# Two-layer attention network on one core: layer 0 with its softmax sums in four groups of 32 columns and an earlier gate grid

## The chip, the core and the metric

One core of a Trainium2 chip runs the whole program in one launch. The engines named here are TensorE (PE), VectorE (DVE), ScalarE (ACT), GpSimd (POOL) and SyncE (SP, which here only issues transfers). The metric is the device time of the program in microseconds.

## What is computed

Input and output are 8 images of 512 channels and 32 x 32 positions (N = 1024). Layer 0 gates each image by a 7 x 7 mask per head and by a weight per channel, and runs self-attention with 8 heads of 64 channels, a residual and a layer norm over the channels. Layer 1 is another attention with two 1 x 1 convolutions. Only layer 0 matters here:

```python
sp = jnp.einsum('bchw,nc->bnhw', x, Wsp) + bsp[None, :, None, None]
mg = _adaptive_avg_pool2d(jax.nn.sigmoid(sp), GH, GW)
mg = (mg > 0.5).astype(x.dtype)
mask = mg[..., ih[:, None], iw[None, :]]
pooled = x.mean(axis=(2, 3))
cw = jax.nn.sigmoid(jax.nn.relu(pooled @ Wse1.T + bse1) @ Wse2.T + bse2)
xf = (x * cw[:, :, None, None]).reshape(B, C, N).transpose(0, 2, 1)
# Q, K, V: 8 heads of xf @ W.T + b
scores = jnp.einsum('bhnd,bhmd->bhnm', Q, K) / d ** 0.5
bias = (1.0 - mf[:, :, :, None] * mf[:, :, None, :]) * NEG
w = jax.nn.softmax(scores + bias, axis=-1)
attn = jnp.einsum('bhnm,bhmd->bhnd', w, V).transpose(0, 2, 1, 3).reshape(B, N, C)
attn = attn @ Wo.T + bo
y = _layernorm(xf + attn, gamma, beta)
```

## The kernel before

Each engine has one long stream of instructions, written by hand, and semaphores between the streams. Layer 0 is a pipeline over images. A body of 32 steps (s = 0 to 31) works on one image's attention; it is written once for the first image ("first"), once as a loop of six passes ("full"), and once for the end ("last"). Two heads make a pair; u = s // 8 is the pair and t = s % 8 the tile of 128 keys. In `step`, PE computes the scores of the tile (`scores`, into `ps_t`), the search scores of the next pair (`search`, into `ps_s`: DVE takes their maxima with `nmax`), one unit of projection work between them (`filler`: queries and keys "qk", values "v", output projection "wo") and the weighing of the values by the exponentials (`weigh`, into `ps_o`). The table `SEARCH` says which search tiles stand in which of a step's three places; `QK_AT`, `V_AT`, `WO_AT`, `MEAN_AT`, `VAR_AT` say which unit stands in which step. Units share two PSUM banks `ps_f` in turn (`BANK`, `BEFORE`); a unit waits until the one that had its bank before is evicted. ACT computes the exponentials of the scores (`prob`), POOL adds them up over the tiles (`collect`, into `zacc`), and after the last tile PE adds up `zacc` over partitions with a matrix of ones (`sums`, four matmuls of 128 x 64, each head's sum repeated in 64 partitions). ACT copies the sums out (`keep_sums`, `zc`) and takes exp(-ln) of them (`invert`, `zi`), DVE refines the inverse by one Newton step (`refine`, two operations), multiplies the pair's output by it (`divide`), and ACT places the result in `attn`. `refine` and `divide` stand in step t = 7 of the next pair.

While one image is attended, the image before it gets its output projection, residual and layer norm (mean by `mean`, variance by `variance`, both by a matmul with `mean_w` on sums that POOL makes in `tot` and `ssq`), and the image two ahead gets its gates: the spatial gate by PE in step 6 (`spatial`), then four transfers that lay the gate out as a grid (`spread_gate`, step 8), `cell_rows` and `cell_mask` on DVE (steps 8 and 9), and 28 transfers of the mask (`store_mask`, step 10). Inverse standard deviation: DVE multiplies the variance from PSUM into `ssq` (`root`, the step after `VAR_AT`), ACT takes its root, POOL multiplies.

All transfers are issued by SP in the order in which they are written in its `step`. SP, too, waits in order: a transfer that waits for a semaphore holds all those written behind it.

In the tail, after the loop, the last image's eight residuals are scaled on ACT, its last pair is inverted and placed, and `tail_project` does the output projection on PE.

## Time and profile before

| quantity | before |
|---|---|
| median of three runs | 4149.65 us (4144.41 to 4151.71) |
| the profiled execution | 4148.3 us |
| its span in the trace | 4146.3 us |
| PE busy | 3754.6 us (91% of the span) |
| DVE busy | 2350.6 us (57%) |
| ACT busy | 1965.8 us (47%) |
| POOL busy | 1782.4 us (43%) |
| first image of layer 0 | 274.5 us |
| six full images | 1835.8 us, 306.0 each |
| last image and tail | 256.5 and 80.7 us |
| layer 1 | 1572.8 us |

The profile is one execution on the chip. The span is the time from its first to its last instruction; the execution's own time is 2.0 us longer. Engines run side by side, so the busy times overlap, and a wait of an engine that nobody waits for costs nothing. In the rows below, "L1090" is line 1090 of the kernel before, "x4" a count, and "[3.74 <-DVE ssq]" the idle time of the engine ahead of that instruction with what ended it. Steps of the fourth image, from its start at 1010.85 us, are quoted as examples; the loop's other images repeat them.

### The profile page before, as it was taken

To read this page: it belongs to the slowest core of one execution; us is meant where nothing else is said; L and a number is where in the kernel's file an instruction comes from. 1 tells how busy PE (TensorE), PEld (TensorE's weight loads), DVE (VectorE), ACT (ScalarE), POOL (GpSimd) and SP (SyncE) were. 2 spreads that over 40 slices of the span, in tenths; PEclk is the share of its full clock that TensorE was granted. 3 is DMA by queue.
4 is the path that set the end of the run, shared out by engine and by line. 5 is a ranking of instruction groups with operands and counts; after the bars stand their busy time and mean duration, and the time that the engine had idled before them with its cause. 6 is when DMAs were issued, how large, how long until landed. Compare 5 with 4: busy or idle time off the path is not lost. (4 is left out here: it accounts for less than half of the span.)

```text
span 4146.3 us, 49550 instructions
## 1 busy us (share of the span) xinstructions
PE 3754.6 (91%) x14816; PEld 2162.4 (52%) x14816; DVE 2350.6 (57%) x2876; ACT 1965.8 (47%) x2783; POOL 1782.4 (43%) x935
## 2 busy tenths in 40 slices
PE   4889899899899899899899974899999999999997
PEld 3545455455455455455456431445555555555554
DVE  4454554554563553553554531567686777768676
ACT  1234344344344344344344443357575665657564
POOL 0455475476575466565466684013031312213030
PEclk7999999999999999999999997899999999999999
DMA  6344424434434434433433312325463635455452
GB/s 213 94 125 138 128 81 147 128 94 134 131 105 119 135 106 116 134 113 111 132 123 113 91 56 73 82 77 159 125 205 88 203 99 177 117 154 170 118 159 82
DMA packets 241685, 513.62 MB, mean 124 GB/s; under 512 B 45008, under 2 KB 50768, under 8 KB 239344
## 3 DMA queue, kind: packets, MB, share of 16 engines
q1 hardware_dynamic: 239344, 509.51, 40.9%
q8 instruction: 145, 2.38, 0.2%
q14 instruction: 148, 1.21, 0.1%
q10 hardware_dynamic: 2048, 0.53, 0.1%
HBM read 326.65 MB, written 115.34 MB: 107 GB/s over the span
## 5 line engine op out<-in xcount | busy, mean ns | idle before, releaser
L1262 POOL TENSOR_TENSOR zacc<-zacc,prob 128x1024 f32<-128x1024 f32 x448 | 1084.6, 2426 | 637.3 <-ACT prob L808 637.2
L1090 DVE TENSOR_REDUCE nmax<-ps_s 128x1 f32<-128x1024 f32 x512 | 626.5, 1224 | 811.4 <-PE ps_s L632 809.2
L808 ACT ACTIVATE prob<-ps_t 128x1024 f32<-128x1024 f32 x512 | 524.3, 1024 | 1178.2 <-PE ps_t L614 619.3
L1804 ACT ACTIVATE prob<-ps_s,nmax 128x1024 f32<-128x1024 f32 x512 | 569.1, 1112 | 505.7 <-DVE nmax L1933 501.4
L1933 DVE TENSOR_REDUCE nmax<-ps_s 128x1 f32<-128x1024 f32 x512 | 602.3, 1218 | 229.9 <-PE ps_s L1635 215.0
L648 PE MATMUL ps_o<-prob,vt 128*64 128x512 f32 x2048 | 510.4, 620 | 1.1 <-ACT prob L808 1.1
L1647 PE MATMUL ps_o<-prob,vs 128*64 128x512 f32 x2048 | 499.9, 609 | 5.1 <-DVE vs L1944 4.4
L613 PE MATMUL ps_t<-qa,ka 128*128 128x512 f32 x1024 | 456.3, 446 | 36.7 <-ACT prob L808 26.7
L632 PE MATMUL ps_s<-ka,qa 128*128 128x512 f32 x1024 | 361.3, 434 | 134.5 <-DVE nmax L1090 96.7
L614 PE MATMUL ps_t<-qb,kb 70*128 70x512 f32 x1024 | 412.4, 403 | 0.0
L520 PE MATMUL ps_f<-x0h,wqk 128*128 128x512 f32 x960 | 354.3, 410 | 20.7 <-DVE ssq L1120 13.1
L632 PEld LDWEIGHTS ps_s<-ka,qa 128*128 128x128 f32 x1024 | 177.6, 193 | 323.3 <-DVE nmax L1090 246.4
L2114 POOL TENSOR_TENSOR al<-stage,ah 128x1024 fp32r<-128x1024 f32 x32 | 76.2, 2380 | 600.8 <-ACT ah L1852 600.8
L613 PEld LDWEIGHTS ps_t<-qa,ka 128*128 128x128 f32 x1024 | 196.8, 192 | 238.4 <-issue 153.1
L1635 PE MATMUL ps_s<-qs,ks 128*128 128x512 f32 x1024 | 285.5, 397 | 27.7 <-ACT prob L1804 19.9
L1259 POOL TENSOR_TENSOR zacc<-prob,ones 128x1024 f32<-128x1024 f32 x64 | 120.5, 1894 | 329.1 <-PE ps_s L656 198.2
L648 PEld LDWEIGHTS ps_o<-prob,vt 128*64 128x64 f32 x2048 | 127.9, 140 | 255.1 <-issue 239.7
L1647 PEld LDWEIGHTS ps_o<-prob,vs 128*64 128x64 f32 x2048 | 124.8, 136 | 245.2 <-issue 222.8
L1635 PEld LDWEIGHTS ps_s<-qs,ks 128*128 128x128 f32 x1024 | 189.0, 189 | 97.0 <-ACT prob L1804 45.9
L520 PEld LDWEIGHTS ps_f<-x0h,wqk 128*128 128x128 f32 x960 | 185.5, 193 | 77.0 <-DVE ssq L1120 15.7
L614 PEld LDWEIGHTS ps_t<-qb,kb 70*128 70x128 f32 x1024 | 197.7, 193 | 47.9 <-issue 13.4
L565 PE MATMUL ps_f<-attn,wo 128*128 128x512 f32 x448 | 221.3, 618 | 0.0
(218 smaller groups left out, 5462.9 us busy)
## 6 DMA issues: line engine op xcount, KB each, us to landing
wm<-split_weights SPq DMA_DIRECT2D x114, 512.0 KB, 4.2
split_queries_keys<-sh SPq DMA_DIRECT2D x128, 256.0 KB, 2.0
split_queries_keys<-sl SPq DMA_DIRECT2D x128, 256.0 KB, 2.2
wqk<-split_qk_weights SPq DMA_DIRECT2D x60, 512.0 KB, 4.3
xraw<-in_x SPq DMA_DIRECT2D x8, 2048.0 KB, 7.7
qa<-split_queries_keys SPq DMA_DIRECT2D x64, 256.0 KB
ka<-split_queries_keys SPq DMA_DIRECT2D x64, 256.0 KB
qb<-split_queries_keys SPq DMA_DIRECT2D x64, 256.0 KB
```

The costliest lines, as they stand in the source:

```text
L520: mm = pe.matmul(dst, w, m, start=c == 0 and n == 0, stop=c == CC - 1 and n == 2)
L613: pe.matmul(halves(ps_t, g), ka[v][j][:, own], halves(qa[v][j], g), start=True, stop=False)
L614: mm = pe.matmul(halves(ps_t, g), kb[j][0:D + 6, own], halves(qb[v][j][0:D + 6, :], g), start=False, stop=True)
L632: mm = pe.matmul(halves(ps_s, g), qa[v][j][:, own], halves(ka[v][j], g), start=True, stop=True)
L648: mm = pe.matmul(halves(ps_o[D * j:D * j + D], g), vt[:, t, u * P + D * j:u * P + D * j + D], halves(prob[SLOT[2 * s + j]], g), start=t == ...
L808: act.activation(prob[SLOT[i]][:], ps_t[:], ACT.Exp).then_inc(exp_ok, 1)
L1090: dve.tensor_reduce(nmax[:, at:at + 1], ps_s[:], AX_X, ALU.max, negate=True).then_inc(max_ok, 1)
L1262: pool.tensor_tensor(zacc[j][:], zacc[j][:], prob[SLOT[2 * s + j]][:], ALU.add).then_inc(zacc_ok, 1)
L1635: mm = pe.matmul(halves(ps_s[j], g), ks[j][:, t * P:(t + 1) * P], halves(qs[u % 2][j], g), start=True, stop=True)
L1647: mm = pe.matmul(halves(ps_o[D * j:D * j + D], g), vs[:, t % 2, j, :], halves(prob[SLOT[2 * s + j]], g), start=t == 0, stop=t == NT - 1)
L1804: act.activation(prob[SLOT[i + j]][:], ps_s[j][:], ACT.Exp, bias=nmax[:, n:n + 1], accum_out=zsum[:, n:n + 1]).then_inc(exp_ok, 1)
L1933: dve.tensor_reduce(nmax[:, n:n + 1], ps_s[j][:], AX_X, ALU.max, negate=True).then_inc(max_ok, 1)
```

## The change

Seven things are changed, all in layer 0.

1. `sums` writes four groups of 32 partitions, one for each head and half of the columns (`ps_s[:, 0:512]`); `keep_sums`, `invert` and `refine` then work on 128 x 512 instead of 128 x 1024 (`zc`, the new `zq`). Eight transfers of 32 x 512 each (`spread_inverse`, step t = 4 of the next pair) lay the refined inverse out in `zi` for `divide`, which stays at t = 7 and waits for them. `refine` moves to t = 2.
2. `spread_gate` moves from step 8 to step 7, ahead of the residual load; `cell_rows` to 9, `cell_mask` to 10, `store_mask` to 11.
3. The mean of the second half moves to step 17, the variances to 18 and 24, with the squares and sums of squares around them; the normalisations and finishes go one per step.
4. The variance is copied out of PSUM by ACT (`root_of`, which also frees the bank), and POOL does the multiplication that DVE did.
5. `SEARCH` for t = 2 is `(2, 3, None)` instead of `(None, 2, 3)`; the spatial gate's unit stands after the first half of the filler and is not counted in the turn of the banks; in step 0 ACT does the exponentials before it evicts the last value unit.
6. In step t = 0 SP loads the next pair's first operands before it stores queries and keys. `store_y` moves from 22 and 27 to 25 and 31, and one weight load from 23 to 26.
7. The last image's residual gets a buffer of its own (`y_last`), is loaded in step 9 of the last body and scaled in steps 25 to 28.

```diff
-        zc = sb("zc", [P, N])
+        zc = sb("zc", [P, HALF])
+        zq = sb("zq", [P, HALF])
...
-        MEAN_AT, VAR_AT = (13, 18), (17, 22)
+        MEAN_AT, VAR_AT = (13, 17), (18, 24)
...
-        SEARCH = {1: (None, 0, 1), 2: (None, 2, 3), 3: (4, 5, 6), 4: (7, 8, 9), 5: (10, 11, 12), 6: (13, 14, 15)}
+        SEARCH = {1: (None, 0, 1), 2: (2, 3, None), 3: (4, 5, 6), 4: (7, 8, 9), 5: (10, 11, 12), 6: (13, 14, 15)}
...
-                bank = (count + len(order)) % 2
+                bank = count % 2
...
+                count += unit[0] != "sp"
...
+                def spread_inverse(it):
+                    sp.wait_ge(zn_ok, it * 2 + 2)
+                    for n in range(4):
+                        j, g = n // 2, n % 2
+                        for to in range(2):
+                            sp.dma_start(halves(zi[D * j + DQ * to:D * j + DQ * to + DQ, :], g),
+                                         zq[DQ * n:DQ * n + DQ, :]).then_inc(zi_in, 16)
...
                     if t == 0 and not (kind == "first" and s == 0):
                         wait(sp, t_ps, mb * 2 * S + 2 * S + 2 * s)
                         load_second_keys(u, 1)
+                    if t == 0 and not late:
+                        first_operands(kind, mb, s)
...
+                    if t == 4 and not (kind == "first" and u == 0):
+                        spread_inverse(it - 1)
...
+                    if kind != "last" and s == 7:
+                        spread_gate(mb + 2)
+                    if kind == "last" and s == 9:
+                        for g in range(NH):
+                            sp.wait_ge(res_in[g], B * 16 - 16)
+                            sp.wait_ge(qk_ps, B * 16)
+                            load_residual(B - 1, g)
...
-                        for g, at in enumerate((22, 27)):
+                        for g, at in enumerate((25, 31)):
...
-                        if s == 8:
-                            spread_gate(mb + 2)
-                        if s == 10:
+                        if s == 11:
                             store_mask(mb + 2)
...
-                        wait(pe, rv_ok, mb * NH + n + 1)
+                        wait(pe, rc_ok, mb * NH + n + 1)
...
                     pe.wait_ge(zacc_ok, it * TILES + TILES)
-                    for g in range(NH):
-                        for j in range(2):
-                            mm = pe.matmul(halves(ps_s[D * j:D * j + D], g), ones[:], halves(zacc[j], g),
-                                           start=True, stop=True)
+                    for n in range(4):
+                        mm = pe.matmul(ps_s[DQ * n:DQ * n + DQ, 0:HALF], ones[:, 0:DQ], halves(zacc[n // 2], n % 2),
+                                       start=True, stop=True)
...
-                    act.activation(zi[:], zc[:], ACT.Ln).then_inc(ze_ok, 1)
+                    act.activation(zq[:], zc[:], ACT.Ln).then_inc(ze_ok, 1)
...
+                def root_of(mb, g, src):
+
+                    act.wait_ge(lv_ps, mb * NH + g + 1)
+                    act.activation(sq[0][:], src, ACT.Identity, bias=eps[:]).then_inc(rc_ok, 1)
...
-                    if prev:
+                    if prev and s:
                         evict(kind, mb, prev)
                     exps(mb, s, 0)
+                    if prev and not s:
+                        evict(kind, mb, prev)
...
+                    if kind == "last" and s - 25 in range(CC):
+                        for k in range(2 * (s - 25), 2 * (s - 25) + 2):
+                            residual(B - 1, k)
...
                 for s in range(S):
                     step("last", B - 2, s)
-                for k in range(UNITS):
-                    residual(B - 1, k)
...
-                    dve.tensor_tensor(zc[:], zc[:], zi[:], ALU.mult).then_inc(zn_ok, 1)
+                    dve.tensor_tensor(zc[:], zc[:], zq[:], ALU.mult).then_inc(zn_ok, 1)
...
-                    dve.wait_ge(zn_ok, it * 2 + 2)
+                    dve.wait_ge(zi_in, it * 128 + 128)
...
-                def root(mb, g, src):
-                    n = mb * NH + g
-                    dve.wait_ge(re_ok, n * 3 + 3)
-                    dve.scalar_tensor_tensor(ssq[:], src, eps[:], ssq[:], ALU.add, ALU.mult).then_inc(rv_ok, 1)
...
+                    if t == 2 and behind:
+                        refine(it - 1)
                     if t == NT - 1 and behind:
-                        refine(it - 1)
                         divide(it - 1)
...
-                        if s == 8:
+                        if s == 9:
                             cell_rows(b)
-                        if s == 9:
+                        if s == 10:
                             cell_mask(b)
...
+                def root_of(mb, g):
+                    n = mb * NH + g
+                    pool.wait_ge(rc_ok, n + 1)
+                    pool.wait_ge(re_ok, n * 3 + 3)
+                    pool.tensor_tensor(ssq[:], ssq[:], sq[0][:], ALU.mult).then_inc(rv_ok, 1)
```

What stands where, at the places that matter. On SP in a full image, steps 6 and 7, before (`yt<-in_x` is the residual load, `kb<-` the second keys):

```order
L304 DMA split_queries_keys<-sh 128x512
L304 DMA split_queries_keys<-sl 128x512
L377 REGISTER_ALU
L285 ISA
L285 DMA yt<-in_x 128x4x512
L265 REGISTER_ALU
L332 DMA kb<-split_queries_keys 4x512
L333 DMA kb<-split_queries_keys 64x512
L332 DMA kb<-split_queries_keys 4x512
L333 DMA kb<-split_queries_keys 64x512
```

and in the same place now:

```order
L277 REGISTER_ALU
L319 DMA split_queries_keys<-sh 128x512
L319 DMA split_queries_keys<-sl 128x512
L277 REGISTER_ALU
L361 DMA grid<-gate 8x256 x4
L300 ISA
L300 DMA yt<-in_x 128x4x512
L277 REGISTER_ALU
L347 DMA kb<-split_queries_keys 4x512
L348 DMA kb<-split_queries_keys 64x512
L347 DMA kb<-split_queries_keys 4x512
```

The four grid transfers now stand right ahead of the residual load; before, they stood behind the loads of x that end step 8.

On DVE in steps 7 to 9, before (`stage` is the division, `rows<-grid` is `cell_rows`, `yt<-ps_f,yt` adds an output projection to the residual):

```order
L1109 TENSOR_TENSOR stage<-stage,zi 128x1024
L1069 REGISTER_ALU
L1071 SCALAR_TENSOR_TENSOR sl<-ps_f,vecs,sh 128x512
L1021 TENSOR_TENSOR sez<-ps_s,vecs 128x4
L1032 ISA
L1035 TENSOR_REDUCE rows<-grid 8x32 x7
L1007 REGISTER_ALU
L1039 TENSOR_SCALAR rows<-rows 8x4x32
L1039 TENSOR_SCALAR rows<-rows 8x3x32
L1007 REGISTER_ALU
L1081 ISA
L1083 TENSOR_TENSOR yt<-ps_f,yt 128x512
```

and in step 9 now (`nmax` are the search reductions):

```order
L1081 RECIPROCAL cw_new<-sez 128x4
L1138 ISA
L277 REGISTER_ALU
L1142 TENSOR_REDUCE nmax<-ps_s 128x1
L1138 REGISTER_ALU
L1142 TENSOR_REDUCE nmax<-ps_s 128x1
L1084 ISA
L1087 TENSOR_REDUCE rows<-grid 8x32 x7
L1059 REGISTER_ALU
L1091 TENSOR_SCALAR rows<-rows 8x4x32
L1091 TENSOR_SCALAR rows<-rows 8x3x32
L1059 REGISTER_ALU
```

The use of the grid has moved behind the two search reductions of step 9; before, an addition and those reductions stood behind it.

On DVE in steps 9 and 10, before (`cells<-rows` begins `cell_mask`):

```order
L1086 ISA
L265 REGISTER_ALU
L1090 TENSOR_REDUCE nmax<-ps_s 128x1
L1086 REGISTER_ALU
L1090 TENSOR_REDUCE nmax<-ps_s 128x1
L1044 TENSOR_REDUCE cells<-rows 8x7 x7
L1007 REGISTER_ALU
L1048 TENSOR_SCALAR cells<-cells 8x7x4
```

and in step 10 now (`zc<-zc,zq` and `zq<-zc,zq` are `refine`):

```order
L1142 TENSOR_REDUCE nmax<-ps_s 128x1
L1153 ISA
L1154 TENSOR_TENSOR zc<-zc,zq 128x512
L1155 REGISTER_ALU
L1156 SCALAR_TENSOR_TENSOR zq<-zc,zq 128x512
L1096 TENSOR_REDUCE cells<-rows 8x7 x7
L1059 REGISTER_ALU
L1100 TENSOR_SCALAR cells<-cells 8x7x4
L1100 TENSOR_SCALAR cells<-cells 8x7x3
L1059 REGISTER_ALU
```

The refinement of the pair before now stands between a search reduction and the cell mask, and the cell mask comes behind the reductions of step 10 instead of those of step 9.

## Rows read from the trace of the kernel before

**Rows 1.** Windows view: us, busy us of PE, PEld, DVE, ACT, POOL, clock, DMA share, GB/s
```profile
1010.90:1315.00 304.10, 277.27 (x1084) 158.81 (x1084) 153.99 (x160) 128.31 (x158) 183.30 (x90) 0.96 0.40 121
```

**Rows 2.** What PE waited for, six full images: us in total, times, longest
```profile
PE ps_s L632 <- DVE nmax L1090: 75.2, 30, 12.3
PE ps_s L632 <- DMA ka<-mask_rows: 25.4, 12, 3.2
PE ps_f L585 <- DVE ssq L1120: 22.5, 6, 3.7
PE ps_f L520 <- DVE ssq L1120: 13.1, 6, 2.2
PE ps_f L520 <- ACT vt L800: 10.9, 5, 2.8
PE ps_f L520 <- DVE sl L1074: 6.1, 6, 1.0
...
PE ps_t L613 <- DMA qb<-nrow: 2.7, 1, 2.7
```

**Rows 3.** Windows view, steps 9, 10, 18 and 23 of the fourth image
```profile
1091.60:1115.90 24.30, 10.47 (x31) 4.62 (x30) 5.06 (x13) 5.67 (x6) 8.43 (x4) 0.71 0.76 218
1115.85:1125.46 9.61, 9.61 (x30) 5.01 (x29) 7.48 (x22) 3.34 (x4) 4.85 (x3) 0.86 0.03 3
...
1187.30:1202.30 15.00, 11.26 (x35) 6.30 (x34) 6.34 (x8) 6.10 (x9) 4.62 (x3) 0.77 0.20 70
...
1237.50:1248.40 10.90, 8.70 (x31) 4.54 (x29) 8.47 (x8) 3.91 (x7) 4.01 (x3) 0.84 0.46 157
```

**Rows 4.** Timeline of DVE, fourth image: start, us, engine, line, out<-in [idle before]
```profile
1036.40 1.22 DVE L1090 TENSOR_REDUCE nmax<-ps_s 128x1 f32<-128x1024 f32 x1 [4.58 <-PE ps_s L632]
...
1079.83 1.16 DVE L1102 TENSOR_TENSOR zc<-zc,zi 128x1024 f32<-128x1024 f32 x1
...
1109.41 2.54 DVE L1035 TENSOR_REDUCE rows<-grid 8x32 f32<-8x160 f32 x7 [23.14 <-DMA grid<-gate]
...
1118.40 2.87 DVE L1053 COPY wide<-cells 8x35 f32<-8x35 f32 x7
```

**Rows 5.** Timeline of SP's queue, fourth image, steps 7 to 12
```profile
1080.07 0.68 SPq L285 DMA_DIRECT2D yt<-in_x  x1
...
1097.91 2.80 SPq L338 DMA_DIRECT2D grid<-gate  x4
...
1122.10 14.66 SPq L344 DMA_DIRECT2D mask_rows<-wide  x28
```

**Rows 6.** Groups by form in layer 0: xcount | busy us, mean ns | idle before
```profile
L1262 POOL TENSOR_TENSOR zacc<-zacc,prob 128x1024 f32<-128x1024 f32 x448 | 1084.6, 2426 | 637.3 <-ACT prob L808 637.2
...
L1102 DVE TENSOR_TENSOR zc<-zc,zi 128x1024 f32<-128x1024 f32 x31 | 62.0, 1999 | 11.4 <-ACT zi L837 11.4
L656 PE MATMUL ps_s<-zacc,ones 128*64 128x512 f32 x248 | 60.9, 612 | 0.0
...
L481 PE MATMUL ps_f<-xraw,wsp 128*32 128x256 f32 x256 | 17.0, 411 | 9.6 <-DMA xraw<-in_x 9.6
```

**Rows 7.** Timeline of POOL, fourth image, steps 16 and 17
```profile
1178.43 1.89 POOL L1259 TENSOR_TENSOR zacc<-prob,ones 128x1024 f32<-128x1024 f32 x1 [1.55 <-PE ps_s L656]
1180.29 1.29 POOL L1273 TENSOR_TENSOR tot<-tot,yt 128x512 f32<-128x512 f32 x1
```

**Rows 8.** Timeline of PE, fourth image, step 3
```profile
1042.65 0.63 PE L632 MATMUL ps_s<-ka,qa 128*128 128x512 f32 x2
```

**Rows 9.** What PE waited for, first image
```profile
PE ps_s L632 <- DVE nmax L1090: 8.0, 5, 6.4
```

**Rows 10.** Timelines of PE and ACT at the end of layer 0
```profile
2497.49 7.11 PE L732 MATMUL ps_f<-attn,wo 128*128 128x512 f32 x12 [4.73 <-ACT attn L841]
...
2490.66 5.73 ACT L848 ACTIVATE yt<-yt,vecs,cw_old 128x512 f32<-128x512 f32 x8
```

More of the change, by code:

```diff
@@ L220, in layer0 @@
         for kind in KINDS:
-            order = [unit for s in range(S) for unit in (extra_unit(kind, s), main_unit(kind, s)) if unit]
+            order = []
+            for s in range(S):
+                both = [unit for unit in (extra_unit(kind, s), main_unit(kind, s)) if unit]
+                order += both[::-1] if ("sp", 0) in both else both
             had = [("v", 2), ("v", 3)]
             BANK[kind, ("v", 3)] = 1
-            for count, unit in enumerate(order):
-                bank = (count + len(order)) % 2
+            count = 0
+            for unit in order:
+                bank = count % 2
                 BANK[kind, unit], BEFORE[kind, unit] = bank, had[bank]
                 had[bank] = unit
+                count += unit[0] != "sp"
+            assert count % 2 == 0
         for count, unit in enumerate([("sp", 0)] + PRE_UNITS):
@@ L345, in store_mask, with first_operands @@
                                          wide[:, r, i:i + 1, :].broadcast_to([HEADS, hi - lo, W])).then_inc(mask_out, 16)
+                def first_operands(kind, mb, s):
+                    u = s // NT
+                    nxt = (u + 1) % PAIRS
+                    if ahead(kind, u):
+                        if kind == "first" and s == 0:
+                            sp.wait_ge(ones_ok, 2)
+                        for i in range(2):
+                            sp.wait_ge(qd_out[i], mb * 64 * PAIRS + 64 * (PAIRS + u + 2) + 1)
+                        load_first_operands(mb + 1 + (u + 1) // PAIRS, nxt, mb * 448 + 1344 if nxt == 0 else None)
+                        load_second_queries(nxt)
                 def step(kind, mb, s):
@@ L350, in step @@
                     nxt = (u + 1) % PAIRS
+                    prev = evicted(kind, s)
+                    late = kind == "first" and s <= NT
                     if t == 0 and not (kind == "first" and s == 0):
@@ L360, in step @@
                             load_wqk(q // 4 + 1, q // 2 % 2)
[L361 to L367 removed]
+                    if t == 0 and late:
+                        first_operands(kind, mb, s)
+                    if t == 4 and not (kind == "first" and u == 0):
+                        spread_inverse(it - 1)
                     if t == 4 and ahead(kind, u):
@@ L592, in extra @@
                     unit = extra_unit(kind, s)
-                    if unit and unit[0] == "sp":
-                        spatial(kind, mb)
-                    elif unit:
+                    if unit and unit[0] != "sp":
                         free(kind, mb, unit)
@@ L1136, in step @@
                         gate_chunks(b)
-                    if normal and s - 1 in VAR_AT:
-                        root(mb, VAR_AT.index(s - 1), ps_f[BANK[kind, ("lv", VAR_AT.index(s - 1))]][:])
                     if prepare and s == SPATIAL_AT + 1:
@@ L1244, in _ @@
                             center(B - 1, g, TAIL_PS[g])
-                for g in range(NH):
-                    root(B - 1, g, TAIL_PS[2 + g])
             @block.gpsimd
```

99 lines of the change are left out of this document (52 added, 47 removed).

## The prediction

> **What bounds the kernel now.** I read the windows by image first, then what TensorE (PE) waits for, then the windows of the steps where it waits, then the other engines around those steps. Layer 0 is a strip of eight images of 32 steps, and only it is edited. One full image takes 304.1 us, of which PE is busy 277.3 [rows 1]; VectorE (DVE) and ScalarE (ACT) are busy half of it or less and GpSimd (POOL) 183, so PE sets the pace and an edit pays only by what it takes from PE's waits, from its slow clock, or from its work. In the six full images the six largest waits that the change touches add up to 75.2 + 25.4 + 22.5 + 13.1 + 10.9 + 6.1 = 153.2 us [rows 2], 25.5 per image. The largest sits in step 9: its window is 24.30 us with 10.47 of PE work [rows 3], because DVE stands 23.14 us in front of its first reduction of the grid, waiting for a transfer [rows 4]. Of PE's 24.30 - 10.47 = 13.8 idle in that step some 2.9 are a wait for mask rows (3.2 the longest [rows 2]) and 10.9 one for a search reduction that is queued on DVE behind the grid (12.3 the longest). The granted clock shows a second loss: 0.71, 0.86, 0.77 and 0.84 of full speed in steps 9, 10, 18 and 23 [rows 3], all right behind the long waits. As (1 - clock) x PE's busy time that is 0.14 x 9.61 = 1.3 in step 10, 0.23 x 11.26 = 2.6 in step 18 and 0.16 x 8.70 = 1.4 in step 23; for step 9, where most of the low mean falls into idle time, I take 1.4 as in step 23. Together 6.7 per image.
>
> **What the change takes away, per full image.**
> *The grid.* The four grid transfers stand behind four 512 KB loads of x on SyncE's (SP's) queue, and were issued at 1097.91 [rows 5]; DVE got them at 1109.41 [rows 4], 8.7 us after their 2.80 us of issue. The change puts them ahead of the residual load that was issued at 1080.07 [rows 5], in step 7, and moves DVE's use of them from step 8 to step 9. Even with the same 8.7 us they land near 1080.1 + 2.8 + 8.7 = 1091.6, where step 9 begins, and DVE now does two searches of that step before it asks for them. So the 10.9 us go.
> *Behind the grid.* Every later load shifts by 2.8 us, but the operands of the next pair now go before the stores and weights of step 8, and gain about that back. What PE waits for mask rows in steps 9 and 25 (25.4 / 6 = 4.2 per image [rows 2]) I expect to fall to 1.0.
> *The variance.* PE waits 22.5 + 13.1 = 35.6 [rows 2] for DVE's multiplication, which holds the PSUM bank until the root is there. ACT now copies the bank out; an activation of that size is 5.73 / 8 = 0.72 us on ACT [rows 10]. POOL does the multiplication, 1.3 to 1.9 us by the two-operand additions of the same size, one of them 1.29 [rows 7], off PE's path. 5.9 per image go; 0.6 comes back at step 23, where DVE's eviction order still lets a filler wait a little.
> *V at step 0 and the query eviction.* 10.9 and 6.1 [rows 2], 2.8 per image: the bank that the first unit takes is no longer that of the unit evicted just then.
> *The sums.* Eight rows of 128x64 are 60.9 / 248 x 8 = 1.96 us per call [rows 6]. Four 32-column groups are seen in the spatial gate only, 256 columns wide: 17.0 / 256 = 0.066 us each [rows 6], 0.133 for 512 columns, 1.06 for eight. From 0 (no overlap) to 0.9 saved per call; I take 0.9, since that row is the same shape, four calls, 3.6.
> Idle 25.5, clock 6.7 and sums 3.6 make 35.8 per image.
>
> **What it puts in their place.** The refinement moves from step 7 of a pair to step 2, between search reductions 3 and 4 on DVE: behind it are queued the reductions that PE waits for. It is two operations on 128x512 whose inputs are both in SBUF. On twice the size one took 1.16 undisturbed [rows 4], but 2.00 on average over 31 [rows 6], while POOL's collection of the exponentials takes 2.43 each and 448 of them run through the layer [rows 6]. So the pair costs 1.2 alone and up to 2 x 2.4 + 1.2 with a POOL operation ahead of each.
> The room: reduction 3 would stand where one starts at 1036.40 in the fourth image, and end at 1037.6 [rows 4]; PE's next search but one comes at 1042.65 [rows 8], and reduction 4 (1.2 us) must be through by then. That is 3.8 us; I count 3.4, since PE gets there sooner where it no longer waits. *Step 3*: 0 to 2.7, I take 0.5. *Step 19*: POOL also has the new root multiplication, and ACT's copy delays an eviction; 0 to 3.3, I take 2.2 plus 0.6 of clock. *Step 27*: normalisation on POOL, 0 to 3.4, I take 1.8 plus 0.4.
> *Step 11* is worse, since the cell mask comes right behind the refinement now: its copies took 2.87 [rows 4], with the small operations around them about 4.5 by my estimate; 2.5 where POOL does not hold the copies, plus an addition of 0.7. 1.2 to 3.2 + 2.5 to 4.5 + 0.7 against the room of 3.4 leaves 1.0 to 5.0; I take 4.2, near the upper end because the copies were seen beside POOL at 2.87, plus 2.2 of clock.
> *Step 17* now holds the second half's mean, a step earlier. It needs POOL's last total, which ended at 1180.29 + 1.29 = 1181.58, behind a collection that waits for the previous sums [rows 7]; PE, whose step began at 1178.2 as those sums ended (the collection that they release starts at 1178.43 [rows 7]) would be ready 1.0 later. So a wait of 2.4 that was not there, plus 0.9 of clock. In the cleanest case POOL is earlier by the 0.9 that the sums save and the wait is 1.5.
> *The spread.* Eight transfers of 32x512 in step 4, with three steps to land before the division. Issue is about 0.52 each by the mask stores (14.66 for 28 [rows 5]), 4.2 in all, landing by the grid's 8.7 at worst; three steps are 24 us. In the second pair they stand behind those 14.66, and still 10 us before the division. Nothing on PE's path.
> Sum: 0.5 + 6.4 + 3.3 + 2.8 + 2.2, plus 1.6 kept of the old waits: 16.8. Net per full image 35.8 - 16.8 = 19.0, times six 114.
>
> **The ends.** The first image has a shorter stand of the same kind (6.4 us [rows 9]), no normalisation, and gets the mask behind the refinement too: 12 saved, 7 put back, 5. In the last image the eight scalings of the residual, 5.73 us on ACT, stand before the work that releases the tail's first projection, and PE waits 4.73 there [rows 10]. They move into steps 25 to 28, where ACT has room; the 4.73, some 2 of clock behind it, and 2 to 3 from sums and spread-out finishing go: 9. The tail's spread (about 12 us) lies under the three projections that follow the sums there.
> Total 114 + 5 + 9 = 128. The profiled execution took 4148.3 (span 4146.3 and 2.0 around it); the median is 1.35 above it. 4148.3 - 128 + 1.35 is about **4021 us**.
>
> **A rule weighed.** The rows show an operation with two SBUF inputs at 1.16 once and 2.00 on average on DVE, and a reduction at 1.22 [rows 4, 6]. The Trainium skill, "SBUF — State Buffer", section "Who interferes with whom", says that a DVE instruction with two SBUF inputs contends with a GpSimd instruction that reads SBUF, that the second to issue blocks fully, and that a reduction never does. The trace agrees in the direction, and this speaks against moving the refinement between reductions; by that rule alone, with POOL ahead each time, the result would be rival B. For the stores of y, moved to steps 25 and 31, "DMA: Bandwidth & Descriptors", section "Issuing engines are not separate DMA queues", says that all transfers share the same 16 engines; by it the store in step 31 runs beside the transfers of the norms that step 0 waits for.
>
> **Rivals.**
> A, *nothing new on the path*: the refinement falls in POOL's gaps and the room of 3.4 holds; the cell mask takes 2.5 with the reduction behind it just in time; the total comes early. For it: DVE is idle half of the time and POOL 40%. Then 35.8 - 1.6 = 34.2 per image, 205, with 12 and 9: 226, time 3924.
> B, *the upper ends everywhere*: steps 3, 19, 27 at 2.7, 3.3 and 3.4 with 1.7 of clock each, step 11 at 5.0 + 3.4, step 17 at 2.4 + 1.7, step 0 at 2.7 + 1.7 (the one wait for norms [rows 2], where the store of y now runs beside them), kept 1.6: 33.1. Then 2.7 per image, 16, plus 9 for the ends: 4125. For it: such operations average near 2.0 and not 1.16 [rows 6].
> C, *the grid is still late*: DVE stands as before in step 9 although the transfer is moved, because the residual load of 1 MB right behind it shares its way. The 10.9 and 2.7 of clock stay: 19.0 - 13.6 = 5.4 per image, 32, with 9 for the tail: 4109. Against it: nothing large is ahead of it any more.
> D, *slower: the spread is late for the division*. DVE would stand there as it now stands for the grid, 23.14 us costing PE 10.9 and 2.7 of clock. It eats the net gain of 19.0 once DVE stands over about 30 us per image, that is a landing some 40 us behind my estimate in the second pair, where the mask stores are ahead of it. Then over 4158; with 40 us of standing about 4190. Against it: the issue rows leave 10 us.
>
> **How the numbers follow.** Forecast 0.55, A 0.20, B 0.13, C 0.07, D 0.05. The range of 8 in 10 reaches below to just under A and above to short of C and B, 3915 to 4105. A difference of 0.2% (8.3 us) is about what a measurement of this kernel can tell from none. Faster: all but D and a thin edge of B and C, 0.93; within it 0.03; slower 0.04.
>
> **What would show it.** In the changed profile: no DVE wait for the grid above 1 us and a step 9 near 10 us; no PE wait for the variance; sums of about 1.0 us per call; waits of PE for search reductions in steps 3, 11, 19, 27 with step 11 the largest; a wait for POOL's total in step 17; the first projection of the tail about 5 us sooner after the last weighing. I would be wrong if step 11 shows under 1 us of wait (then A), if the clock stays low for other reasons than these waits, or if the division waits for the spread.

## The result, and the profile after

The changed kernel takes 4095.62 us (median of 4 runs, 4092.34 to 4109.65) against 4148.74 before: a ratio of 0.9879, with a 95% interval of 0.9855 to 0.9904. So it is 53 us faster, 1.2%, where 4021 was forecast. It lies inside the stated range, but at less than half of the forecast gain of 128. Two rivals gave times nearer to it than the forecast: C, a grid that is still late (4109), whose condition did not come about, and B, waits at their upper ends (4125).

By stretches of the profiled executions (span 4092.8 after, 4146.3 before; images are counted from their first score, so the first is 0.2 longer here than in the table ahead):

| stretch | before | after | difference | forecast |
|---|---|---|---|---|
| first image | 274.7 us | 277.5 us | +2.8 | -5 |
| six full images | 1835.8 | 1780.4 | -55.4 | -114 |
| last image and tail | 337.2 | 332.0 | -5.2 | -9 |
| layer 1 (not edited) | 1572.8 | 1577.3 | +4.5 | 0 |

Layer 1 took between 1571 and 1579 us in the profiled executions of all the kernels below, so its 4.5 is the spread between executions. A full image takes 296.7 us, 9.2 less than before; 19.0 less was forecast.

The counterpart of [rows 2] is what PE waited for in the six full images of the changed kernel (us in total, times, longest):

```profile
PE ps_s L667 <- DVE nmax L1142: 72.9, 30, 3.7
PE ps_s L667 <- DMA ka<-mask_rows: 26.5, 12, 3.8
PE ps_f L622 <- POOL tot L1318: 13.4, 6, 2.2
PE ps_s L672 <- DVE nmx L1149: 3.0, 6, 0.5
PE ps_s L525 <- DVE pooled L1063: 2.9, 6, 0.5
PE ps_t L648 <- DMA qb<-nrow: 1.8, 2, 1.4
PE ps_f L557 <- DVE sl L1126: 1.1, 6, 0.2
```

The waits for the variance (35.6 us) and for the values (10.9) are gone, and that for the query eviction is down from 6.1 to 1.1. But the two largest rows read almost as before: 72.9 for search reductions (75.2 before) and 26.5 for mask rows (25.4). The first is another wait under the same name, and so is a third of the second. Of the reductions, one wait of 9.7 to 12.3 us per image in step 9 has become about 12 us in five places (2.6 in step 3, 0.6 in step 10, 3.7 in step 11, 2.0 in step 19, 3.3 in step 27). Of the mask rows, 16.7 us stood in step 9 and 8.7 in step 25; now it is 18.1 in step 9, none in step 25, and 8.5 in step 1, where none had stood. The new row is POOL's total, 13.4.

The steps in which most of these waits sit, in the windows view of the fourth image (columns as in [rows 3]): steps 3, 9, 11, 17, 19 and 27.

```profile
1019.59:1030.58 10.99, 8.39 (x35) 5.22 (x34) 8.82 (x6) 2.96 (x4) 4.94 (x3) 1.00 0.18 43
1074.26:1086.95 12.69, 10.27 (x33) 5.00 (x29) 3.32 (x4) 4.55 (x7) 8.43 (x4) 0.87 1.02 285
1095.70:1111.15 15.45, 11.73 (x32) 5.34 (x31) 11.60 (x27) 3.70 (x5) 5.59 (x5) 0.78 0.05 7
1154.02:1167.02 13.00, 10.74 (x39) 6.13 (x35) 4.46 (x6) 4.10 (x7) 9.69 (x6) 0.87 0.52 134
1175.96:1186.52 10.56, 8.60 (x36) 5.15 (x34) 8.39 (x7) 4.63 (x8) 6.86 (x4) 1.00 0.14 51
1243.21:1257.75 14.54, 11.27 (x35) 6.22 (x34) 9.53 (x7) 3.75 (x5) 7.27 (x5) 0.77 0.17 65
```

Step 9 fell from 24.30 us [rows 3] to 12.69. Step 11 now takes 15.45 and step 27 14.54, and the granted clock fell behind four of the six waits: 0.87, 0.78, 0.87, 0.77.

What holds the reductions in step 3 is seen in the timelines of DVE, POOL and PE, fourth image, end of step 2 and step 3 (start, us, engine, line, instruction, idle ahead of it):

```profile
1018.40 1.23 DVE L1142 TENSOR_REDUCE nmax<-ps_s 128x1 f32<-128x1024 f32 x1 [2.24 <-PE ps_s L667]
1019.54 2.58 DVE L1154 TENSOR_TENSOR zc<-zc,zq 128x512 f32<-128x512 f32 x1
1022.16 2.74 DVE L1156 SCALAR_TENSOR_TENSOR zq<-zc,zq 128x512 f32<-128x512 f32 x1
1024.82 1.21 DVE L1142 TENSOR_REDUCE nmax<-ps_s 128x1 f32<-128x1024 f32 x1
```

```profile
1019.17 2.40 POOL L1307 TENSOR_TENSOR zacc<-zacc,prob 128x1024 f32<-128x1024 f32 x1 [2.62 <-ACT prob L848]
1021.83 2.52 POOL L1307 TENSOR_TENSOR zacc<-zacc,prob 128x1024 f32<-128x1024 f32 x1 [0.26 <-ACT prob L848]
```

```profile
1026.09 0.73 PE L667 MATMUL ps_s<-ka,qa 128*128 128x512 f32 x2 [2.60 <-DVE nmax L1142]
```

POOL's collection runs from 1019.17 to 1021.57; the first refinement operation is issued 0.37 us after its start and ends at 1022.12, 0.55 after its end. The second collection runs from 1021.83 to 1024.35, the second operation is issued 0.33 after its start and ends at 1024.90, again 0.55 after. Reduction 4 starts at 1024.82, as soon as DVE is free; PE has waited 2.60 us for it when it goes on at 1026.09. In the tail, with POOL idle, the same two operations take 0.69 us each, from the timeline of DVE there:

```profile
2447.89 0.69 DVE L1154 TENSOR_TENSOR zc<-zc,zq 128x512 f32<-128x512 f32 x1 [36.77 <-ACT zq L877]
2448.62 0.69 DVE L1156 SCALAR_TENSOR_TENSOR zq<-zc,zq 128x512 f32<-128x512 f32 x1
```

Of the 64 refinement operations of this execution, the 53 that began while POOL was at work ended 0.55 us behind POOL's operation (0.56 in a few); the other 11 took 0.69.

### The profile page after: what moved, and what is told of

It reads as the page before. It is cut to its first block and busy times, and to the rows that moved or that the text cites. A ratio compares the mean times of both kernels' runs of the same rounds, so it can differ in the third digit from the quotient of the medians.

```text
span 4092.8 us, 49898 instructions
## 1 busy us (share of the span) xinstructions
PE 3731.1 (91%) x14816; PEld 2154.7 (53%) x14816; DVE 2346.6 (57%) x2860; ACT 1934.8 (47%) x2799; POOL 1797.5 (44%) x951
## 3 DMA queue, kind: packets, MB, share of 16 engines
q14 instruction: 154, 1.26, 0.1%
## 5 line engine op out<-in xcount | busy, mean ns | idle before, releaser
L683 PE MATMUL ps_o<-prob,vt 128*64 128x512 f32 x2048 | 530.7, 642 | 1.1 <-ACT prob L848 1.1
L667 PE MATMUL ps_s<-ka,qa 128*128 128x512 f32 x1024 | 373.8, 448 | 139.8 <-DVE nmax L1142 100.6
L667 PEld LDWEIGHTS ps_s<-ka,qa 128*128 128x128 f32 x1024 | 186.8, 200 | 326.8 <-DVE nmax L1142 215.1
```

Of the source, the lines that this page charges most:

```text
L667: mm = pe.matmul(halves(ps_s, g), qa[v][j][:, own], halves(ka[v][j], g), start=True, stop=True)
L683: mm = pe.matmul(halves(ps_o[D * j:D * j + D], g), vt[:, t, u * P + D * j:u * P + D * j + D], halves(prob[SLOT[2 * s + j]], g), start=t == ...
```

## The experiments

Two theories for the reductions. **L**: each refinement operation reads two tiles in SBUF and stands until the POOL collection that began before it is over. **W**: it is the work as such (1.2 to 1.4 us without POOL) between two reductions, or the inverse coming late, that PE waits for. Where a version was timed in one run only, there is no interval for it; the four runs of the changed kernel spread over 17 us.

**The same place without the second input.** Both operations become reductions of the same tiles, so this kernel leaves the refinement out.

```diff
...
-                    dve.tensor_tensor(zc[:], zc[:], zq[:], ALU.mult).then_inc(zn_ok, 1)
+                    dve.tensor_reduce(aside[:, 0:1], zc[:], AX_X, ALU.max).then_inc(zn_ok, 1)
-                    dve.scalar_tensor_tensor(zq[:], zc[:], 2.0, zq[:], ALU.subtract, ALU.mult).then_inc(zn_ok, 1)
+                    dve.tensor_reduce(aside[:, 1:2], zq[:], AX_X, ALU.max).then_inc(zn_ok, 1)
```

> The changed kernel with the two refinement operations replaced, in the same place and with the same waits, by two reductions over the same 128x512 tiles into a spare column; so the refinement is left out of the computation, its place on VectorE is not. A reduction of twice the size takes 1.22 us in every row, whatever GpSimd does, so two of these take about 1.3 us, as the refinement would undisturbed. Theory L: the waits in steps 3, 19 and 27 fall below 0.6 us each and that of step 11 below 2; time 3995 to 4040. Theory W: they stay above 1.5 us each, time within 15 us of 4095.

One run gave 4018.4 us, inside the 3995 to 4040 of theory L. The timeline of DVE in the same place, and POOL's collection beside it:

```profile
989.00 1.22 DVE L1143 TENSOR_REDUCE nmax<-ps_s 128x1 f32<-128x1024 f32 x1 [2.24 <-PE ps_s L668]
990.14 0.68 DVE L1155 TENSOR_REDUCE aside<-zc 128x1 f32<-128x512 f32 x1
990.86 0.69 DVE L1157 TENSOR_REDUCE aside<-zq 128x1 f32<-128x512 f32 x1
991.79 1.23 DVE L1143 TENSOR_REDUCE nmax<-ps_s 128x1 f32<-128x1024 f32 x1 [0.24 <-PE ps_s L668]
```

```profile
989.77 2.41 POOL L1308 TENSOR_TENSOR zacc<-zacc,prob 128x1024 f32<-128x1024 f32 x1 [2.61 <-ACT prob L849]
```

The collection began 0.37 us ahead of the first one, as in the changed kernel, and the two took 0.68 and 0.69 instead of 2.58 and 2.74. PE's waits in steps 3, 19 and 27 are gone; the row for reductions reads 22.8 us in 12 waits, all in steps 10 and 11. So W is out for these three steps. Step 11 kept 3.2 of its 3.7, where below 2 was expected: there the amount of work on DVE does it, as W has it, even with two operations that POOL doesn't hold.

A reduction also writes less than a refinement operation does. Rows of the changed kernel settle that. Its additions of an output projection write the same 128x512 from two inputs, one in PSUM and one in SBUF. POOL was at work at the start of 42 of the 56, and all took the same time (shortest, median and longest in ns):

```profile
L1135 DVE TENSOR_TENSOR yt<-ps_f,yt x56: 672/691/692, 483.9 to 2318.9; 128x512 f32<-128x512 f32 x56
```

So it is the second input in SBUF that makes the difference for the refinement.

**The refinement one place earlier.** It goes between the two reductions of step t = 2.

```diff
                     if tiles[0] is not None:
                         search(it + 1, tiles[0])
+                    if t == 2 and behind:
+                        refine(it - 1)
...
-                    if t == 2 and behind:
-                        refine(it - 1)
                     if t == NT - 1 and behind:
```

> The changed kernel with the two refinement operations one place earlier on VectorE: between the two search reductions of step t = 2 (tiles 2 and 3) and not behind the second. Theory L (each of the two operations, with both inputs in SBUF, stands until the collection that GpSimd had begun before it is over): in the changed kernel GpSimd's collection of step 2 ends at 1313.03 and the next begins at 1315.67, so both operations fit in that gap, which ends before reduction 3 comes up at 1314.90. The waits of TensorE for a reduction in steps 3, 19 and 27 (2.6, 2.0, 3.3 us) fall to about 0.4 each, step 11 (3.7) to 0.5 to 2, and with the slow clock behind them 10 to 16 us per image and some 10 in the first image go: 3995 to 4030 us. Theory W (it is the 1.2 us of work between reductions, or the inverse coming late, that TensorE waits for): the waits move to another step and the time stays within 15 us of 4095.

4000.33 us (3994.18 to 4003.65), a ratio to before of 0.9653 (0.9634 to 0.9673): 95 us from moving two instructions by one place, as theory L had it. The same stretch on DVE and POOL:

```profile
977.97 1.22 DVE L1142 TENSOR_REDUCE nmax<-ps_s 128x1 f32<-128x1024 f32 x1 [1.58 <-PE ps_s L667]
979.11 1.01 DVE L1154 TENSOR_TENSOR zc<-zc,zq 128x512 f32<-128x512 f32 x1
980.15 0.69 DVE L1156 SCALAR_TENSOR_TENSOR zq<-zc,zq 128x512 f32<-128x512 f32 x1
981.45 1.23 DVE L1142 TENSOR_REDUCE nmax<-ps_s 128x1 f32<-128x1024 f32 x1 [0.60 <-PE ps_s L667]
```

```profile
977.20 2.37 POOL L1307 TENSOR_TENSOR zacc<-zacc,prob 128x1024 f32<-128x1024 f32 x1 [2.62 <-ACT prob L848]
982.22 2.39 POOL L1307 TENSOR_TENSOR zacc<-zacc,prob 128x1024 f32<-128x1024 f32 x1 [2.65 <-ACT prob L848]
```

The first operation begins 0.46 us before POOL's collection ends and is through 0.55 behind it; the second falls into POOL's gap between 979.57 and 982.22 and takes 0.69, and DVE even waits 0.60 for reduction 3. What PE waits for reductions in the six full images fell from 72.9 to 24.5 us, all of it in steps 10 and 11: step 11 kept 3.5 us, where 0.5 to 2 was expected (in step 10 the second operation now begins beside a collection and takes 2.83). These images became 282.2 us long on average, 14.5 shorter; 8.1 of that are the waits, and the other 6.4, by difference, the slow clock that had followed them. The windows of the six full images bear this out (before, changed, and with the refinement moved; columns as in [rows 1]):

```profile
400.50:2236.31 1835.81, 1675.76 (x6506) 959.08 (x6505) 925.06 (x955) 769.82 (x949) 1099.97 (x541) 0.95 0.40 121
```

```profile
403.04:2183.47 1780.43, 1657.12 (x6505) 952.47 (x6505) 928.34 (x942) 747.78 (x961) 1112.53 (x553) 0.96 0.43 131
```

```profile
394.10:2087.26 1693.16, 1616.77 (x6505) 940.05 (x6505) 879.38 (x942) 748.13 (x961) 1107.29 (x553) 0.99 0.46 138
```

With the same matmuls PE was busy 40.3 us less, 6.7 per image, at a granted clock of 0.99 instead of 0.96.

**The mask rows.** All twelve transfers of the next pair's first operands added to one count, which the first search waited for; now each head of the pair has its own.

```diff
...
-                            sp.dma_start(dst.bitcast(F32), src).then_inc(a_in, 16)
+                            sp.dma_start(dst.bitcast(F32), src).then_inc(a_in[j], 16)
...
+                    if i < 2:
+                        pe.wait_ge(a_in[i], it * 96 + 96)
                     if i == 0:
-                        pe.wait_ge(a_in, it * 192 + 192)
...
```

> The changed kernel with the arrival of the next pair's first operands counted for each head of the pair: the first search waits for the six transfers of its own head, the second for the other six, where both waited for all twelve. Theory Q (TensorE waits in steps 1 and 9, 26.5 us in the six full images, because the twelve transfers take some 8 us to issue and the engines are full, and the first search needs only the earlier half): the waits for mask rows fall by half or more, to 5 to 13 us, time 4060 to 4085. Rival (with the 16 engines full the two halves land nearly together, so the wait only moves from the first search to the second): the sum of these waits falls by less than 5 us and the time by less than 8.

One run gave 4070.1, 26 below the changed kernel and as expected, and the row of PE's waits reads:

```profile
PE ps_s L669 <- DMA ka<-mask_rows: 8.1, 9, 1.5
```

Of 26.5 us 8.1 are left: the second half lands behind the first, and is needed later.

**The total first.** POOL's total of unit 7 goes ahead of the collection that waits for the sums.

```diff
+                    if kind != "first" and s == 16:
+                        total(mb, 7)
                     collect(kind, mb, s, 0)
                     if kind != "first":
-                        if s - 9 in range(UNITS) and (s - 9) % CC:
+                        if s - 9 in range(UNITS - 1) and (s - 9) % CC:
```

> The changed kernel with GpSimd's last total (unit 7, step 16) ahead of the collection that waits for the sums of that step, not behind it. Theory T (the mean in step 17 waits 2.2 us because that total stands behind a collection which can start only when the sums are through): the wait of 13.4 us in the six full images goes to below 2, with its clock 13 to 20 us, time 4075 to 4083. Rival (VectorE's addition of unit 7 is itself late in step 16): the wait stays above 1 us per image, time above 4087.

One run gave 4084.3, 11 below the changed kernel's median and 8 below its fastest run. The wait for the total is gone in all six images, as theory T had it, but the time is a little above the stated 4075 to 4083: the six full images took 12.8 us less, though the wait for mask rows rose from 26.5 to 30.4, while the last image and tail took 338.3 instead of 332.0 us, since one wait there for the last pair's maxima (`nmx`) was 7.1 us long instead of 2.5.

**The sums undone.** The changed kernel with the sums, the refinement (step 7) and the inverse of before.

```diff
...
-                    for n in range(4):
-                        mm = pe.matmul(ps_s[DQ * n:DQ * n + DQ, 0:HALF], ones[:, 0:DQ], halves(zacc[n // 2], n % 2),
-                                       start=True, stop=True)
+                    for g in range(NH):
+                        for j in range(2):
+                            mm = pe.matmul(halves(ps_s[D * j:D * j + D], g), ones[:], halves(zacc[j], g),
+                                           start=True, stop=True)
...
-                    if t == 2 and behind:
+                    if t == NT - 1 and behind:
                         refine(it - 1)
-                    if t == NT - 1 and behind:
                         divide(it - 1)
```

> The changed kernel with only its sums undone: four matmuls of 128x64 again, the refinement on 128x1024 in step 7 of the pair right ahead of the division, no spreading. Theory L: the place of the refinement costs about 95 us (what moving it gave back), the smaller sums save 0.9 us x 31 = 28; undoing both gives 4095.6 - 95 + 28 = 4029, between 4010 and 4045, with no wait for reductions in steps 3, 19, 27. Rival: two operations on 128x1024 in step 7 stand beside GpSimd as long there, the division is late and TensorE waits for VectorE's evictions: above 4080.

One run gave 4003.0: without the new sums the rest of the change is worth 144 us, and the sums as they were put in, with their refinement and spreading, cost 93 of them. The rows of PE's waits that changed:

```profile
PE ps_s L663 <- DMA ka<-mask_rows: 17.7, 6, 4.2
PE ps_f L553 <- DVE sl L1120: 17.3, 6, 2.9
PE ps_s L663 <- DVE nmax L1139: 3.6, 6, 0.6
```

The reductions are down to 3.6, all in step 10; step 11 waits no longer, so with the cell mask it was the refinement's work in step 10 that had filled DVE there. A new wait of 2.9 stands in step 24 for DVE's eviction, just behind the refinement of 128x1024 in step 23. The time is below the expected 4010 to 4045: that sum took for the place of the refinement only the 95 us of the run before, in which step 11 kept its wait, and the wait for mask rows is smaller as well.

**The grid alone.** The kernel before with the second part of the change only.

```diff
+                    if kind != "last" and s == 7:
+                        spread_gate(mb + 2)
...
-                        if s == 8:
-                            spread_gate(mb + 2)
-                        if s == 10:
+                        if s == 11:
                             store_mask(mb + 2)
...
-                        if s == 8:
+                        if s == 9:
                             cell_rows(b)
-                        if s == 9:
+                        if s == 10:
                             cell_mask(b)
```

> The kernel before with only the second part of the change: the grid's transfers in step 7, its use in steps 9 and 10, the mask's stores in step 11. Theory G: the wait of 10.9 us in step 9 and most of the slow clock behind it go, 12 to 14 us per image; the cell mask behind the reductions of step 10 gives back 1 to 4 in step 11 even without a refinement there. Net 8 to 13 per image, with 3 to 8 in the first: 4145.5 - (51 to 86), between 4060 and 4095. Rival C: the grid still comes late beside the residual load and VectorE stands for it in step 9: above 4125.

One run gave 4122.7: 24 us, not 51 to 86. It is not rival C, as PE's waits show:

```profile
PE ps_s L632 <- DMA ka<-mask_rows: 42.6, 12, 6.9
PE ps_s L632 <- DVE nmax L1090: 25.7, 30, 2.8
```

The wait for reductions fell from 75.2 to 25.7, but that for mask rows rose from 25.4 to 42.6, up to 6.9 us in step 9, and step 11 waits up to 2.8 for the cell mask, with no refinement beside it but with the search tiles of step 10 in their old places. The grid's wait had begun after another, for operands, that the grid's own transfers now push back; it was not 10.9 us that stood to be gained there.

**All three together.** Refinement, counts and total as above.

> The three edits of the runs before in one kernel: the refinement between the two reductions of step t = 2, two counts for the operands, the total ahead of the collection. Each alone was measured at 95, 26 and 11 us below the changed kernel's 4095.6. If the three waits are separate, the savings add up: 4095.6 - 132 = 3964, between 3950 and 3980. Rival: a shorter step brings TensorE to the mask rows sooner (their wait rose from 26.5 to 28.7 us where only the refinement was moved), so part of it is given back: above 3985.

3938.35 us (3930.23 to 3947.25), ratio 0.9504 (0.9477 to 0.9531): 157 us below the changed kernel, more than the 132 that the three gave one by one and below the stated 3950 to 3980; nothing was given back. Full images take 273.7 us on average; step 11 still waits 3.6 to 4.2, in two pieces.

**Half of the cell mask a step later**, on top of the three.

```diff
...
-                        if s == 11:
+                        if s == 12:
                             store_mask(mb + 2)
...
                         if s == 10:
                             cell_mask(b)
+                        if s == 11:
+                            cell_rest(b)
...
```

> The kernel of e_three with the cell mask in two: its reductions and thresholds stay in step 10, its copies and scalings go to step 11, the stores of the mask to step 12. Where the wait of step 11 (3.5 us with the refinement moved) is VectorE's run of work without a gap from the grid's reduction to reduction 4, half of it goes: 1.5 us or less there, 2 to 4 us per image with the clock, 12 to 25 below e_three. Rival: the wait moves to step 12, where reductions and a gating operation stand as well: within 8 us of e_three.

3956.95 us (3950.89 to 3968.07; 0.9522 to 0.9579 of before), 19 above e_three, whose slowest run took 3947.25: the expectation fell. The rival had the mechanism, a wait that moves to step 12, but not the time, which it had within 8 us. The row for reductions reads

```profile
PE ps_s L669 <- DVE nmax L1146: 36.0, 21, 3.2
```

with 2.4 to 3.2 us in step 11 in five of six images and 3.2 in step 12 in all: the halves made two waits.

**The second pair's refinement in step 13**, its spreading in step 14, on top of the three.

```diff
-                    if t == 2 and behind:
+                    if t == (5 if u == 1 and kind != "last" else 2) and behind:
                         refine(it - 1)
...
-                    if t == 4 and not (kind == "first" and u == 0):
+                    if t == (6 if u == 1 and kind != "last" else 4) and not (kind == "first" and u == 0):
                         spread_inverse(it - 1)
```

> The kernel of e_three with the refinement of the second pair only (steps 8 to 15, where VectorE also has the grid and the cell mask) moved from step 10 to step 13, and its spreading from step 12 to 14. If step 11's wait (3.6 to 4.2 us in e_three) is the refinement and the cell mask in one unbroken run on VectorE, it falls below 1 us and no other step gets a new one: 3 to 4.5 us per image with some clock, 18 to 35 below e_three's 3938, between 3903 and 3922. Rival: the spreading is now late for the division of step 15, or step 13 takes over the wait, as step 12 did when half of the mask was moved: 3935 or more.

3928.72 us (3920.45 to 3937.17), ratio 0.9488 (0.9467 to 0.9509): the fastest version, 10 below e_three, though not clear of it by the intervals. Step 11's wait is gone in the full images, which again puts it down to the refinement and the cell mask together; step 13 has one of 2.0 instead. So both halves of the expectation came true in part, and the time lies between their ranges.

**The sums against no sums, both well placed.** e_old_sums with the two counts and the earlier total.

> The kernel of e_old_sums (the changed kernel with its sums undone) with the two counts and the earlier total. It differs from e_three by the new sums alone, with the refinement where it fits. If the smaller sums are worth what their matmuls show (1.96 to 1.06 us, 31 times, 28 us) minus the step 11 wait that they bring (about 3.7 us and little clock in seven images, 26), the two kernels are within 15 us of each other: 3925 to 3955. If VectorE's wait in step 24 (2.9 us and 1.7 of clock, seen with the old sums only) stays, this one is 10 to 30 slower than e_three: 3950 to 3970.

3950.01 us (3946.72 to 3955.54), ratio 0.9541 (0.9525 to 0.9557). The kernels with the new sums take 3938 and 3929: where the refinement mostly keeps clear of POOL's operations the sums give 12 to 21 us, against a cost of 93 where the change had put it. The 21 is clear by the intervals, the 12 is not. The wait of 2.9 in step 24 stayed, as the second half of the expectation had it.

## Why the prediction fell short

**Right.** The grid no longer holds DVE; the variance and the values left the list of waits, and the query eviction is down to 1.1 in all; the sums take 34.1 / 256 x 8 = 1.07 us per call where 1.06 was worked out from the spatial gate's row; step 17 waits 2.2 (2.4 forecast) for POOL's total, and the run with the total first shows that mechanism. Step 11 was sized at 4.2 and waits 3.7, as its working had it: in the fourth image the refinement takes 2.3 there, the cell mask 4.1 and the addition 0.6, against a room of 3.4. The division never waits for the spread inverse in the full images, so rival D had no part, and the waits for the norms, 1.8 us in all six images, did not grow as rival B had them. In the tail PE's 4.73 us ahead of the first projection are gone. The groups by form in layer 0 (columns as in [rows 6]) have the second refinement operation before, and the refinement and the sums in the changed kernel:

```profile
L1104 DVE SCALAR_TENSOR_TENSOR zi<-zc,zi 128x1024 f32<-128x1024 f32 x31 | 69.9, 2255 | 1.1
```

```profile
L1154 DVE TENSOR_TENSOR zc<-zc,zq 128x512 f32<-128x512 f32 x32 | 73.0, 2281 | 56.2 <-ACT zq L877 56.2
...
L1156 DVE SCALAR_TENSOR_TENSOR zq<-zc,zq 128x512 f32<-128x512 f32 x32 | 59.8, 1867 | 1.1
...
L691 PE MATMUL ps_s<-zacc,ones 128*32 128x512 f32 x256 | 34.1, 605 | 0.0
```

**The step that failed first: the price of the refinement.** The prediction gave "up to 2 x 2.4 + 1.2 with a POOL operation ahead of each", and then for step 3 "0 to 2.7, I take 0.5". Measured: 2.6 in every full image, and 2.0 in step 19 and 3.3 in step 27, where 2.2 and 1.8 were taken. The two operations took 5.3 us in step 3, close to the upper end of 6.0, and the room was 2.7 and not 3.4, since PE came sooner. The prediction gives no working for the 0.5. Twice the average of 2.00 in [rows 6] less the room would give 0.6, and rival A counts on POOL being idle 40% of the time: both take POOL's operations as if they came at random. They do not: the exponentials of a step end at fixed points of that step, POOL starts on them at once, and the refinement was put right at such a point, in every image alike (the 2.6 repeats six times). Two operations of 0.69 took 2.28 and 1.87 on average, about as long as those of twice the size before, 2.00 [rows 6] and 2.26: halving the data saved next to nothing, because their time is POOL's. The Trainium skill ("SBUF — State Buffer", sections "Who interferes with whom" and "Summary: rules for kernel authors") says that with two SBUF inputs on DVE against a GpSimd instruction that reads SBUF the second to issue blocks fully, and that a reduction never contends on this chip. The trace agrees with the first in the ends 0.55 us behind POOL's, and the run with reductions with the second. The prediction weighed this rule and set it to a rival with 0.13; the order of the two kernels, beside the times of the exponentials, could have told that it applies in step 3.

**The clock behind those waits** was put at 0.6, 0.4 and 2.2 us in steps 19, 27 and 11 and 0 in step 3, 3.2 per image. Moving the refinement, with which the waits of steps 3, 19 and 27 went, gave back 6.4 per image beyond the waits.

**The second failed step: "What PE waits for mask rows ... I expect to fall to 1.0".** It was 4.2 per image and is 4.4, by itself 3.4 of the missing gain. In step 9 of the fourth image the last operand is issued 0.9 us earlier in the image than before, but PE comes for it 0.6 earlier too. In step 1 the wait is new: step 0 now takes 7.94 us where it took 11.50, so PE is there before the operands. In step 25 alone it went, as forecast. The timeline of SP's queue in the fourth image, steps 8 and 9, the last transfer of each half, PE's searches in steps 1 and 9, and the window of the 11 us up to the second of them:

```profile
1066.56 0.68 SPq L300 DMA_DIRECT2D yt<-in_x  x1
...
1072.52 0.26 SPq L332 DMA_DIRECT2D ka<-mask_rows  x1
...
1075.64 0.26 SPq L332 DMA_DIRECT2D ka<-mask_rows  x1
```

```profile
1009.24 0.72 PE L667 MATMUL ps_s<-ka,qa 128*128 128x512 f32 x2 [1.53 <-DMA ka<-mask_rows]
...
1082.61 1.21 PE L667 MATMUL ps_s<-ka,qa 128*128 128x512 f32 x2 [2.42 <-DMA ka<-mask_rows]
```

```profile
1071.00:1082.00 11.00, 9.19 (x35) 3.69 (x33) 2.09 (x3) 5.76 (x8) 6.62 (x4) 1.00 1.04 250
```

The DMA engines' busy share is 1.04 at 250 GB/s for these 11 us, with a residual of 1 MB ahead of the operands; PE's search starts 7.0 us behind the issue of the last mask row, after a wait of 2.42. A shorter step 9 shows this wait, it doesn't remove it: in the run with the grid alone it took back 17 of the 50 us that the reductions gave.

**The first image** was to gain 5 and lost 2.8. Steps 19 and 27 wait 3.2 us each there too, though nothing is normalised in it: the extra work on POOL to which the prediction put these waits is not needed for them; the collections alone do it. What PE waits for mask rows there rose from 1.9 to 4.8 us, and for reductions from 8.0 [rows 9] to

```profile
PE ps_s L667 <- DVE nmax L1142: 11.4, 4, 4.1
```

**The ends** gave 5.2 of the 9. Up to its last sums the last image is 7.8 us shorter (270.2 before, 262.3 now); the tail behind them is 2.6 longer. There, with PE waiting, the root now takes an ACT copy of 0.69 and a POOL multiplication of 1.26 in place of DVE's 0.75, twice.

Of the 19.0 forecast per full image, 9.2 came. By the rows of PE's waits in the six images (all but the 2.9 for `pooled`, which stayed), waits fell by 6.2 per image, from 155.9 to 118.7 us in all, where 12.8 were forecast. Of the 6.6 between, 3.4 are the mask rows, 2.9 the four steps behind a refinement (11.6 measured, 8.7 taken), and the rest small waits such as the 0.6 in step 10. The sums gave the 3.6, and the clock gave nothing where 2.6 were forecast: PE's busy time fell by 3.1 per image, less than the sums alone take off. (Rival B's terms add up to 33.0, not 33.1; its time stays 4125.)

## What to carry to other kernels

Before moving an operation of two SBUF inputs on VectorE, write down when GpSimd's operations start in that step: here they were tied to the step, not random, and the same two instructions cost 95 us of 4096 more in one place than one place earlier. A wait that is removed uncovers the one that lay behind it, here transfers that were already late; ask what arrives next, and whether a count asks for more than the next instruction needs. Price a gap of TensorE with the clock behind it, which here cost nearly as much again as the gaps.

## What was not expected of the hardware

Two VectorE operations at half the size took about as long on average as at full size, 2.28 and 1.87 us against 0.69 alone; each one that began beside a GpSimd operation ended 0.55 us behind it. A second input is not the only way to be held: an operation of the cell mask on 8x28 with one input (`cells<-cells`) took 0.17 us with GpSimd idle and 1.8 to 2.0 in the seven images where GpSimd was at work. And equal waits were not followed by equal clocks: the 2.6 us in step 3 left the granted clock at 1.00 in the fourth image, where that step took 11.0 us, while the same step with the same wait took 14.0 in the third.
